# Two 16-head cross-attentions: values stationary in four column groups, tiles written out, one block

### What is the reference?

```python
# L2
Q = (q @ w_q.T + b_q).reshape(B, Sq, H, HEAD_DIM).transpose(0, 2, 1, 3)   # H = 16, HEAD_DIM = 16
K = (k @ w_k.T + b_k)...
V = (v @ w_v.T + b_v)...
scores = jnp.einsum('bhqd,bhkd->bhqk', Q, K) / jnp.sqrt(jnp.float32(HEAD_DIM))
attn = jax.nn.softmax(scores, axis=-1)
ctx = jnp.einsum('bhqk,bhkd->bhqd', attn, V)
return ctx.transpose(0, 2, 1, 3).reshape(B, Sq, D) @ w_o.T + b_o
# L3: no biases on q, k, v, o, and
dist = (query_pos[:, :, None] - key_pos[:, None, :]).astype(scores.dtype)
scores = scores + -_slopes(NUM_HEADS)[None, :, None, None] * dist[:, None, :, :]
scores = jnp.where(mask[:, None, :, :] == 0, -jnp.inf, scores)
m = jnp.max(scores, axis=-1, keepdims=True)
e = jnp.exp(scores - m)
attn = e / (1.0 + jnp.sum(e, axis=-1, keepdims=True))
```

### What was edited?

The product with the values is turned: the values of two heads (32 columns) are the weights and the transposed probabilities stream, so that the result lands transposed, in partitions 0, 32, 64 or 96 onwards of its bank, and needs no transpose of its own. Since the queries then lie along the free axis, the division by the sums is done on the probabilities: VectorE adds up the exponentials, and GpSimd multiplies all 1,024 of them by the reciprocals. The column of ones goes. Normalising moves from VectorE to ScalarE. Banks are shared by both batches except for the scores: one for transposed rows and queries, one for the output, two for each batch's scores, two for transposed probabilities. The tiles are written out in 24 steps (16 tiles, and 8 to run out) instead of looped, with constant addresses, and the order of work within a step is new on each engine. Preparation and tiles are in one block. In the L3 stage the position rows stand twice, in partitions from 0 and from 64, and their product uses a row group of 64 for each bank; 14 transfers instead of 7 bring them.

(Of the removed lines only the first of each run are shown; the rest stand in the kernel before.)

```diff
-        V1 = sb("V1", [P, BATCH, HALF_XH, 2, XD + 1])
-        MIX = XH * (XD + 1)
+        V1 = sb("V1", [P, BATCH, HALF_XH, 2, XD])
+        less_mean = sb("less_mean", [P, ALL_TILES])
...
+        CQ, MO, SCORES, PROBS_T, KEYS, VALUES = 0, 1, 2, 6, 6, 7
+
+        def each_tile(step):
+            for n in range(ALL_TILES + AHEAD):
+                step(lambda op, behind: op(Tile((n - behind) // BATCH, (n - behind) % BATCH)) if 0 <= n - behind < ALL_TILES else None)
...
+                    for at in (0, P // 2):
+                        for j in range(PARTS):
+                            own = slice(at + PARTS * j, at + PARTS * (j + 1))
+                            sp.dma_start(query_rows[own].rearrange("i t p -> i (t p)"), of_query.rearrange("i t p -> i (t p)"))\
+                              .then_inc(rows_loaded, 16)
+                            sp.dma_start(key_rows[own].rearrange("i b h n -> i (b h n)"),
+                                         of_slope[j:j + 1].rearrange("i r n -> i (r n)").broadcast_to((PARTS, BH * CTX))).then_inc(rows_loaded, 16)
+                        own = slice(at + PARTS * PARTS, at + PARTS * PARTS + PARTS)
+                        sp.dma_start(key_rows[own].rearrange("i b h n -> i (b h n)"), of_key.rearrange("i r n -> i (r n)"))\
                           .then_inc(rows_loaded, 16)
...
+                def transposed(m):
+                    pe.wait_ge(s.c_ready.sem, s.c_ready.at(m.it, m.k))
+                    pe.wait_ge(s.cT_ready.sem, s.cT_ready.at(m.it, m.k - 1))
+                    pe.wait_ge(s.q_ready.sem, s.q_ready.at(m.it, m.k - 1))
+                    for ch in range(DCH):
+                        mm = pe.transpose(ps[CQ][:, ch * P:(ch + 1) * P], e.cs[:, m.b, ch * P:(ch + 1) * P], e.ident[:])
+                    mm.then_inc(s.cT_psum.sem, 1)
+
+                def queries(m):
+                    pe.wait_ge(s.cT_ready.sem, s.cT_ready.at(m.it, m.k))
+                    for half in range(2):
+                        for ch in range(DCH):
+                            mm = pe.matmul(ps[CQ][:, D + half * P:D + (half + 1) * P], wq[:, ch, half * P:(half + 1) * P], e.cT[:, m.b, ch, :],
+                                           start=(half, ch) == (0, 0), stop=ch == DCH - 1, skip_group_check=True)
+                    mm.then_inc(s.q_psum.sem, 1)
+
+                def scores(m):
+                    if m.n == 0:
+                        pe.wait_ge(s.kT_ready.sem, s.kT_ready.at(0))
+                        if not biased:
+                            pe.wait_ge(rows_loaded, 2 * (2 * PARTS + 1) * 16)
+                    pe.wait_ge(s.q_ready.sem, s.q_ready.at(m.it, m.k))
+                    pe.wait_ge(s.max_ready.sem, s.max_ready.before(m.it, m.k))
+                    banks = [ps[SCORES + 2 * m.b + g] for g in range(2)]
+                    rows = [slice(g * P // 2, (g + 1) * P // 2) for g in range(2)]
+                    if not biased:
+                        t = m.it + m.b * TILES
+                        for g in range(2):
+                            pe.matmul(banks[g], e.ident_bf[:], mask[:, t:t + 1, :].broadcast_to((P, HALF_XH, CTX)), start=True, stop=True)
+                        for g in range(2):
+                            pe.matmul(banks[g], query_rows[rows[g], t, :],
+                                      key_rows[rows[g], m.b, :, :].rearrange("p (half g a) n -> p half g (a n)", half=2, g=2)[:, :, g, :],
+                                      start=False, stop=True, skip_group_check=True)
+                    for half in range(2):
+                        for g in range(2):
+                            mm = pe.matmul(banks[g][:, half * D:(half + 1) * D], qT[rows[g], m.b, half, :], flat(keys[rows[g], half, m.b, :, :]),
+                                           start=biased and half == 0, stop=True, skip_group_check=True)
+                    mm.then_inc(s.scores_psum.sem, 1)
+
+                def probs_transposed(m):
+                    if m.n == 0:
+                        pe.wait_ge(s.v_ready.sem, s.v_ready.at(0))
+                    pe.wait_ge(s.scaled.sem, s.scaled.at(m.it, m.k))
+                    pe.wait_ge(s.probsT_ready.sem, s.probsT_ready.at(m.it, m.k - 1))
+                    for j in range(XH // 2):
+                        mm = pe.transpose(ps[PROBS_T + j // 4][:, (j % 4) * P:(j % 4 + 1) * P],
+                                          probs[:, m.b, 2 * j:2 * j + 2, :].rearrange("p h n -> p (h n)"), e.ident[:])
+                    mm.then_inc(s.probsT_psum.sem, 1)
+
+                def mix_transposed(m):
+                    pe.wait_ge(s.probsT_ready.sem, s.probsT_ready.at(m.it, m.k))
+                    pe.wait_ge(s.x_done.sem, s.x_done.at(m.it, m.k - 1))
+                    for j in sorted(range(XH // 2), key=head_of):
+                        ch, row = head_of(j) * XD // P, head_of(j) * XD % P
+                        mm = pe.matmul(ps[MO][row:row + 2 * XD, ch * P:(ch + 1) * P], flat(V1[:, m.b, j, :, :]), probsT[:, m.b, j, :],
+                                       start=ch == 0, stop=True, skip_group_check=True)
+                    mm.then_inc(s.mixT_psum.sem, 1)
+
+                def projected(m):
+                    pe.wait_ge(s.mixT_ready.sem, s.mixT_ready.at(m.it, m.k))
+                    for ch in range(DCH):
+                        mm = pe.matmul(ps[MO][:, D:2 * D], oT[:, m.b, ch, :], wo[:, ch, :], start=ch == 0, stop=ch == DCH - 1)
+                    mm.then_inc(s.out_psum.sem, 1)
+
+                def step(behind):
+                    behind(queries, 2)
+                    behind(projected, 5)
+                    behind(probs_transposed, 4)
+                    behind(scores, 2)
+                    behind(transposed, 1)
+                    behind(mix_transposed, 4)
+
+                each_tile(step)
...
+            @block.scalar
+            def _(act_):
+                def normal(m):
+                    k = m.it + m.b * TILES
+                    if m.n == 0:
+                        act_.wait_ge(s.norm_ready.sem, s.norm_ready.at(0))
+                    act_.wait_ge(s.cT_psum.sem, s.cT_psum.before(m.it, m.k))
+                    nc.scalar.activation(e.cs[:, m.b, :], e.x[:, k, :], ACT.Identity, scale=e.rstd[:, k:k + 1], bias=less_mean[:, k:k + 1])\
+                      .then_inc(s.c_ready.sem, 1)
+
+                def copy_c(m):
+                    act_.wait_ge(s.cT_psum.sem, s.cT_psum.at(m.it, m.k))
+                    act_.wait_ge(s.q_psum.sem, s.q_psum.before(m.it, m.k))
+                    nc.scalar.copy(flat(e.cT[:, m.b, :, :]), ps[CQ][:, 0:D]).then_inc(s.cT_ready.sem, 1)
+
+                def copy_qT(m):
+                    act_.wait_ge(s.q_psum.sem, s.q_psum.at(m.it, m.k))
+                    act_.wait_ge(s.scores_psum.sem, s.scores_psum.before(m.it, m.k))
+                    if biased:
+                        nc.scalar.activation(qT[:, m.b, 0, :], ps[CQ][:, D:D + P], ACT.Identity, bias=bq[:, 0:1])
+                        nc.scalar.activation(qT[:, m.b, 1, :], ps[CQ][:, D + P:2 * D], ACT.Identity, bias=bq[:, 1:2]).then_inc(s.q_ready.sem, 1)
+                    else:
+                        nc.scalar.copy(flat(qT[:, m.b, :, :]), ps[CQ][:, D:2 * D]).then_inc(s.q_ready.sem, 1)
+
+                def exp(m):
+                    act_.wait_ge(s.max_ready.sem, s.max_ready.at(m.it, m.k))
+                    nc.scalar.activation(flat(probs[:, m.b, :, :]), flat(probs[:, m.b, :, :]), ACT.Exp, scale=float(XD) ** -0.5)\
+                      .then_inc(s.probs_ready.sem, 1)
+
+                def copy_probsT(m):
+                    act_.wait_ge(s.probsT_psum.sem, s.probsT_psum.at(m.it, m.k))
+                    act_.wait_ge(s.mixT_psum.sem, s.mixT_psum.before(m.it, m.k))
+                    nc.scalar.copy(flat(probsT[:, m.b, :, :]), flat(e.psum[:, PROBS_T:PROBS_T + 2, :])).then_inc(s.probsT_ready.sem, 1)
+
+                def copy_oT(m):
+                    act_.wait_ge(s.mixT_psum.sem, s.mixT_psum.at(m.it, m.k))
+                    act_.wait_ge(s.out_psum.sem, s.out_psum.before(m.it, m.k))
+                    nc.scalar.copy(flat(oT[:, m.b, :, :]), ps[MO][:, 0:D]).then_inc(s.mixT_ready.sem, 1)
+
+                def step(behind):
+                    behind(exp, 3)
+                    behind(copy_probsT, 4)
+                    behind(copy_c, 1)
+                    behind(copy_oT, 4)
+                    behind(normal, 0)
+                    behind(copy_qT, 1)
+
+                each_tile(step)
...
+                v.scalar_tensor_tensor(less_mean[:], e.mean_var[:, :, 0], -1.0, e.rstd[:], ALU.mult, ALU.mult).then_inc(s.norm_ready.sem, 1)
...
-        begin(2, *two)
...
                 def maxima(m):
                     v.wait_ge(s.scores_psum.sem, s.scores_psum.at(m.it, m.k))
-                    dve.link(v.tensor_reduce(top[:, m.b, :], scores_of(m), AX.X, ALU.max))
+                    of = e.psum[:, SCORES + 2 * m.b:SCORES + 2 * m.b + 2, :].rearrange("p a (h n) -> p (a h) n", n=CTX)
```

(112 more changed lines are left out.)

175 lines of the change are left out of this document (14 added, 161 removed).

### What does the profiler show before the change?

The page is one execution under the profiler, slowest core; times in us unless marked ns, Lnnn a source line. Parts: engine busy times, 40 slices in busy tenths (PEclk is TensorE's granted clock), DMA queues, the critical chain, the costliest instruction groups (busy, mean ns, idle before and its releaser), DMA issues. The chain is left out here.

```text
span 1709.9 us, 30492 instructions
## 1 busy us (share of the span) xinstructions
PE 1424.5 (83%) x9374; PEld 1140.0 (67%) x9375; DVE 1038.9 (61%) x2850; ACT 743.9 (44%) x1776; POOL 438.7 (26%) x474
## 2 busy tenths in 40 slices
PE   1987999999999999999997888199465699539992
PEld 1774677777777777777775557178452588438992
DVE  2435766767667777777765663667687566542223
ACT  0313555556555656655553342045276244112330
POOL 3312222222222223323321146111212100056321
PEclk9988999999999999999998889599785799769996
DMA  8000000000001000000005352430100000122104
GB/s 310 1 1 1 1 2 1 0 1 0 0 26 33 1 2 0 0 0 0 1 1 201 135 172 97 164 136 0 38 1 1 4 0 0 50 60 78 45 30 154
DMA packets 29224, 74.73 MB, mean 44 GB/s; under 512 B 7778, under 2 KB 13171, under 8 KB 27346
## 3 DMA queue, kind: packets, MB, share of 16 engines
q1 hardware_dynamic: 22322, 55.58, 8.7%
q0 software_dynamic: 6816, 18.14, 3.4%
HBM read 54.36 MB, written 20.88 MB: 44 GB/s over the span
## 5 line engine op out<-in xcount | busy, mean ns | idle before, releaser
L1069 PE MATMUL banks<-l_ffn_in_wqkv,l_ffn_hT 128*128 128x512 f32 x384 | 181.7, 610 | 0.8 <-ACT l_ffn_hT L1232 0.8
L1152 PE MATMUL banks<-l_ffn_h2T,l_ffn_in_w 128*128 128x128 f32 x1408 | 175.8, 277 | 0.0
L1152 PEld LDWEIGHTS banks<-l_ffn_h2T,l_ffn_in_w 128*128 128x128 f32 x1408 | 167.0, 192 | 7.3 <-issue 5.7
L1254 ACT ACTIVATE l_ffn_work<-l_ffn_work,l_ffn_att_bias 128x256 f32<-128x256 f32 x256 | 126.4, 495 | 76.5 <-DVE l_ffn_att_bias L1405 76.5
L1283 ACT ACTIVATE l_ffn_gate<-banks,l_ffn_layer_cols 128x128 f32<-128x128 f32 x160 | 51.7, 364 | 183.5 <-PE banks L1152 170.2
L1069 PEld LDWEIGHTS banks<-l_ffn_in_wqkv,l_ffn_hT 128*128 128x128 f32 x384 | 69.2, 194 | 75.4 <-issue 74.2
L1160 PE MATMUL banks<-l_ffn_in_w,l_ffn_ff 128*128 128x256 f32 (+1 forms) x384 | 107.8, 396 | 1.3 <-DVE l_ffn_ff L1458 0.5
L1018 POOL TENSOR_TENSOR l_ffn_rden_wide<-l_ffn_att_rden,ones 128x512 f32<-128x512 f32 x32 | 33.2, 1039 | 261.7 <-DVE l_ffn_att_rden L1416 261.7
L2396 DVE COPY l_plan_c_all<-l_ffn_in_w 128x1024 f32 x39 | 31.0, 795 | 102.1 <-PE banks L2330 89.8
L265 POOL TENSOR_TENSOR rstd<-mean_var,neg_half 128x1 f32 x48 | 26.3, 549 | 257.6 <-DVE mean_var L258 257.6
L1291 ACT ACT_TABLE_LOAD x68 | 87.2, 1283 | 1.2
(11 more groups left out here) (429 smaller groups left out, 3436.1 us busy)
## 6 DMA issues: line engine op xcount, KB each, us to landing
l_plan_rows<-l_plan_pairs SPq DMA_DIRECT2D x16, 512.0 KB, 7.4
l_ffn_in_w<-in_L_w SPq DMA_DIRECT2D x2, 4096.0 KB, 18.2
l_ffn_in_down<-in_L_down SPq DMA_DIRECT2D x1, 4096.0 KB, 14.1
l_plan_pairs<-l_plan_rows SPq DMA_DIRECT2D x4, 1024.0 KB, 7.0
l_plan_table<-l_plan_rows SPq DMA_DIRECT2D x8, 512.0 KB, 2.8
l_ffn_in_wqkv<-in_L_wqkv SPq DMA_DIRECT2D x1, 3072.0 KB, 11.8
l_ffn_in_w<-in_L_w SPq DMA_DIRECT2D x4, 640.0 KB, 12.1
x_res<-in_x SPq DMA_DIRECT2D x4, 512.0 KB, 5.1
```

What stands on the lines that cost most here:

```text
L1069: mm = pe.matmul(ps[:, (Q, K, V)[n], :], hT[:, m.b, m.odd, ch, 1 - ch:P + 1 - ch], wqkv[:, bass.ds(m.layer, 1), ch, n * INNER:(n + 1) * IN ...
L1152: mm = pe.matmul(ps[:, HIDDEN[pair], to:to + P], w1[:, ch, at:at + P], h2T[:, ch, m.b, :], start=(j % 2, n, ch) == (0, 0, 0), stop=ch == D ...
L1254: ex = nc.scalar.activation(work[:, m.b, slot, :], work[:, m.b, slot, :], ACT.Exp, bias=bias[:, m.b, slot:slot + 1], scale=-1.0, accum_out ...
```

### How long did it take before?

| | before |
|---|---|
| median of three runs | 1715.43 us |
| profiled execution, its own time | 1711.89 us |
| its span | 1709.9 us |
| TensorE / VectorE / ScalarE / GpSimd busy | 83 / 61 / 44 / 26% |
| L2 stage: first product of the preparation, start of the tiles' block | 1101.2, 1108.7 us |
| L2 stage: first scores, last statistics on GpSimd (its successor starts at 1222.2) | 1113.2, about 1222 us |
| L2 steady part, 1125 to 1210 us: TensorE, VectorE, ScalarE, GpSimd busy | 84.45, 64.74, 45.45, 15.41 us of 85 |
| L3 stage: first product of the preparation, start of the tiles' block | 1327.2, 1341.3 us |
| L3 stage: first scores, its successor's start | 1346.5, 1468.3 us |
| L3 steady part, 1366 to 1470 us, its end included: TensorE, VectorE, ScalarE, GpSimd busy | 97.70, 67.39, 40.39, 8.90 us of 104 |
| granted TensorE clock in the two steady parts | 1.00, 0.95 |

### What was predicted before the run?

TensorE was taken to bound both cross-attentions before, VectorE after. Gains of 13.5 + 18 us in periods and 4 and 2 at the starts, less about 1 a stage, net 35: 1715.4 - 35 = 1680 us, between 1663 and 1698.

### Faster or slower?

Run time went down by 2.6%.

The kernel with the change takes 1669.64 us (median of 8 runs, 1668.31 to 1670.63); the kernel before, run beside it, 1714.59 us. The ratio is 0.9738 (95% interval 0.9727 to 0.9748): 45 us less, where 35 were forecast.

What follows compares the result with a forecast made beforehand.

Steps and rivals of the forecast that it cites:

- A step shrinks by 0.9 us in the L2 and 1.2 us in the L3 stage: Steady tiles of both cross-attention stages: fifteen periods shortened by 0.9 us (L2) and 1.2 us (L3) give 13.5 + 18 us.
- VectorE becomes the limit, with 5.0 us of work a tile and 5.3 with gaps: Both stages after the change: VectorE limits each tile at 5.0 us, 5.3 with gaps, and 5.5 with the sink.
- TensorE's need: TensorE's work per tile after the change: about 4.8 us, in the L3 stage about 5.2.
- GpSimd's multiply takes 2.35 us and adds latency, no period: GpSimd's new multiply over 1,024 elements: 2.35 us, with its other work 4.0 us a tile, adding latency and no period.
- The first scores start 4 and 2 us sooner: Stage starts: one block with the preparation starts first scores some 4 us sooner in L2, 2 in L3.
- The longer chain of a tile gives back about 1 us in each stage: Both stages: a tile's longer chain of work costs about 1 us in each, taken off the gain.
- TensorE, waiting for VectorE, is granted its lower clock: Rival, 32 tiles: TensorE's 4.8 us becomes near 9, 2.5 us more a tile, 1790 us; chance of slower 0.05.

### Why was the prediction right, and where its sizes were off?

**The main cause.** Before, TensorE was busy for 84.45 of 85 us of the L2 steady part, and its largest item was the product of probabilities and values, 1.87 us a tile, followed by two transposes of the result. With the values as weights in four column groups the product takes 0.65 us and the transposes go. The step from tile to tile fell from 6.10 to 5.04 us in the L2 stage and from 6.85 to 5.39 in the L3 stage, which is 34.9 of the 45 us. That it is the column groups, and not the turning, was shown by widening the weights with zeros to 128 columns: the product took 1.95 us, TensorE was busy for 64.00 of 64 us, and the kernel took 1695.9 us instead of 1669.6. The overlap is needed for that: the product streams 16 times 128 columns in 0.65 us, where the projection takes 1.03 us for half as many. The structure without the turned product (one block, written-out tiles, normalisation on ScalarE, position rows in two row groups) took 1697.1 us: 17 of the 45 us. The other 27 need the column groups together with what feeds them. With the transposed probabilities put back into the score banks, and the order on TensorE changed for it, the kernel took 1702.6 us, and with the normalisation put back on VectorE 1689.3. These amounts don't add up to the gain, because each run lets another engine or another round set the step.

**"A step shrinks by 0.9 us in the L2 and 1.2 us in the L3 stage."** Right in mechanism, a little small: by the mean over 15 steps it was 1.02 and 1.30 us, 34.9 us in all where 31.5 were summed. In the L2 stage two errors partly cancel: the old step was read from one distance of 6.26 us, the longer of two that alternate in the two-tile loop (6.10 is the other, and the mean of all 15 steps was 6.09), and the new one was put at 5.3 us where it is 5.04. In the L3 stage the old step was put at 6.77 us (6.80 in the mean) and the new one at 5.5; steady it is 5.39, and only a first step of 7.66 us makes the mean 5.50.

**"VectorE becomes the limit, with 5.0 us of work a tile and 5.3 with gaps."** Right for the L2 stage, by a somewhat different sum: what closes the step is the round of subtraction, exponential, sum, reciprocal and maximum, 5.04 us. The exponential on ScalarE (1.06 us) is part of it, while add and statistics (about 1.0 us), which the prediction counted, run beside the exponential; that the 5.0 us come so near is partly luck. This is read from the trace, and no run took the add or the statistics away. With half of the sum left out its step fell from 5.04 to 4.83 us, with half of the projection left out it stayed at 5.04. Wrong for the L3 stage: half of the sum changed nothing (5.39 us), half of the projection gave 5.25. TensorE's need was put at 4.8 and 5.2 us and is 4.83 and 5.39. What makes up the 0.19 us in the L3 stage no run shows. The weight loads there show gaps without a releaser that the estimate doesn't have, where the shape of the row and column groups changes: 0.4 us before the position rows, 0.3 before the transposes of the normalised rows and 0.2 before the value product. But the products are recorded as busy for all of that time (60.00 of 60 us), so how much of the gaps is lost isn't known. The Trainium skill, "TensorEngine Tiling (Array Packing)", Key Properties, says that a change of tiling mode drains TensorE; the gaps without a releaser stand at three of the four such changes of a step, and at the fourth the weight loads wait 0.2 us for the copy of the transposed rows.

**"GpSimd's multiply takes 2.35 us and adds latency, no period."** It takes 1.90 us. GpSimd's work in a step (1.90, 0.20, 0.56 and 0.73 us in the L2 stage, 3.4 us where 4.0 were summed) fits in 5.04 us, as said. What was not foreseen is what it does to VectorE: with the normalisation left on VectorE, that instruction took 1.13 us instead of 0.41, because it met the multiply. The change had moved it to ScalarE, where it takes 0.60 us; so this cost, 20 us for the kernel, didn't arise.

**"The first scores start 4 and 2 us sooner."** Right: to the first maximum it is 4.6 and 1.4 us. In the L3 stage the position rows do hold the start back: first products and queries are done at 1316.1 us, and the scores wait until 1325.6 for the last of 14 transfers. Behind that wait the granted clock is 0.50 for 8 us (1326 to 1334 us), the second tile's queries take 2.08 instead of 1.16 us, and ScalarE loads a table (1.28 us) before its first exponential. The first step of the L3 stage is 7.66 us long.

**"The longer chain of a tile gives back about 1 us in each stage."** This step failed, and it is 6 of the 10 us by which the sum was off. From the last maximum to the next part it is 0.8 us less in the L2 and 3.2 us less in the L3 stage. The estimate counted what comes in front of the last product and not what goes away behind it. In front, between the last exponential and the transposes that follow it, now lie 4.2 us in the L2 and 3.8 in the L3 stage, for the sum and the multiply; before it was 1.7 and 2.2 us, in which the transposes only stood behind work of the tile before. From the start of the last product to the add of its result it was 6.0 and 6.3 us and is 2.3 in both: the product takes 0.64 instead of 1.98 us, and reciprocal, division and transposes no longer stand behind it. For the L3 stage, before (two lines) and after:
```profile
1459.61 1.98 PE L2716 MATMUL banks<-L__V,L__probsT 128*128 128x34 f32 x16
...
1465.87 0.42 DVE L1538 TENSOR_TENSOR x_res<-banks,x_res 128x256 f32<-128x256 f32 x1 [3.32 <-PE banks L2730]
```
```profile
1421.06 0.64 PE L2668 MATMUL banks<-L__probsT,L__V 128*32 128x128 f32 x16 [1.10 <-ACT L__probsT L2720]
...
1423.37 0.42 DVE L2815 TENSOR_TENSOR x_res<-banks,x_res 128x256 f32<-128x256 f32 x1 [3.92 <-PE banks L2675]
```
The granted clock differs too in this stretch (the columns are the length, the busy times of TensorE, its weight loads, VectorE, ScalarE, GpSimd, then the clock).

Before, from 1455 us on, and after the change, from 1415 us on, the end of the L3 stage:
```profile
1455.00:1467.00 12.00, 8.34 (x37) 6.32 (x36) 3.93 (x13) 1.76 (x3) 0.89 (x2) 0.66 0.00 0
```
```profile
1415.00:1425.00 10.00, 4.64 (x48) 2.97 (x48) 4.18 (x11) 2.75 (x5) 5.11 (x11) 1.00 0.00 0
```
Before, part of it ran at 1.2 GHz (a mean of 0.66), and the last projection took 2.07 us; after the change all of it ran at 2.4 GHz (1.00), and the projection took 1.13. In the L2 stage both kernels meet the lower clock at the end (a mean of 0.75 over the last 11 us before, 0.83 over the last 10 after), and there the gain is the smaller one: after the change the projection of the tile before the last takes 2.08 us, and the last transposes stand behind it. How much of the difference the clock makes wasn't tried.

**"TensorE, waiting for VectorE, is granted its lower clock."** This rival, with its 1790 us, didn't come: the granted clock was 1.00 in both steady parts after the change, with TensorE recorded as busy for 63.09 of 64 and 60.00 of 60 us, its weight loads for 45.97 and 44.58. The lower clock came only at the edges, at the end of the L2 stage and in the first 8 us of the L3 stage.

### What carries over to other kernels?

When a small operand meets a large one in a product that bounds the kernel, make the small one the weights and put its pieces in different column groups: here the gain came only with the array really cut (0.65 against 1.95 us). Before such a step is counted, sum the next engine and the rounds through buffers and hand-overs as well, and name what each round is made of: an instruction that runs beside the round doesn't count, one on another engine inside it does. Here the kernel without the column groups, the one with shared banks and another order, and the one with the normalisation on VectorE each lost 20 us or more, with an L2 step of 5.9 us. A latency term at the end of a stage is to be summed instruction by instruction for the last tile, with what goes away as well as what comes, and a step read from a loop of two tiles is to be averaged over both.

### What did the runs show of the hardware that was not expected?

- A VectorE instruction that normalises (subtracts the mean of each row and multiplies by one over its deviation) from SBUF to SBUF (128x256, f32) took 0.41 us alone and 1.13 us when GpSimd's 1.90 us multiply was under way; it ended 0.15 us after it. VectorE's reduction from SBUF over 1,024 elements kept its 1.22 us, but in these traces it hardly stood beside the multiply. The subtraction, which reads PSUM, kept its 1.23 us with the multiply beside it.
- Weights of 32 columns in four column groups load in 0.38 us for 16 loads, of 128 columns in 1.86 us; the 16 f32 passes take 0.65 us in the four groups, a third of the 1.95 us at full width.
- Where row or column groups change, the weight loads pause for 0.17 to 0.42 us without any releaser in the waits; in the L3 stage that is about 0.9 us of each 5.39 us step. The products are recorded as busy meanwhile, so how much of it is lost isn't known.
